# Ten of fourteen mask products of self-attention's second score pass replaced by selects on GpSimd

### Which function is being tuned?

```python
def _block_mask(seq_len):                      # seq_len 256, BLOCK_SIZE 64, NUM_GLOBAL 4
    i = jnp.arange(seq_len)[:, None]
    j = jnp.arange(seq_len)[None, :]
    window = jnp.abs(i - j) <= BLOCK_SIZE // 2
    glob = (i < NUM_GLOBAL) | (j < NUM_GLOBAL)
    return window | glob

q, k, v = proj(Wq, bq), proj(Wk, bk), proj(Wv, bv)         # each (64, 16, 256, 16)
scores = jnp.einsum('bhsd,bhtd->bhst', q, k) * SCALE
scores = jnp.where(_block_mask(S)[None, None], scores, -jnp.inf)
attn = jax.nn.softmax(scores, axis=-1)
out = jnp.einsum('bhst,bhtd->bhsd', attn, v)
...
x = _layernorm(x + _L0_attn_ref(x, ...))       # then cross-attention and the feed-forward part
```

### Which lines change?

In pass two, ten of the 14 units lose their mask product; the scores start their bank themselves, and the probabilities of masked places are set to zero afterwards in SBUF by two GpSimd selects, one for each side of the window. The last four units of the order keep a mask product other than before (mask2). The keys of both pass-two tiles are taken in another rotation (132 to 259 and 4 to 131 of the extended sequence, of which the last four are the global tokens), so that the tile of 256 queries has its global keys on its last four partitions, and the queries' columns begin at 0. The products with v wait for GpSimd's semaphore as well. The lists of all engines are reordered, and GpSimd gets one. The outputs and the residual are now in plain order, so that x1 is stored by one transfer and not three, and the row maxima are written into the stacked q by one transfer and not three, in the cross-attention too.

```diff
-SELF_PE = """s s q0 s e s e q1 s e k0 s e s e wo k1 s e s e s e pv s e s e pv s e s e e pv e nm v pv"""
-SELF_ACT = """q0 e e q1 e p2q k0 e e k1 e p2k e ln e e e e e e e nm"""
-SELF_DVE = """tb s s norm s t2 q0 s q1 s s k0 s k1 s y s s xo s s ta s s v"""
+ON_POOL = (0, 1, 2, 3, 4, 5, 6, 8, 10, 11)
+
+SELF_PE = """s q0 s s q1 e s e s e k0 e s e s k1 s s e wo e e pv e s s e e pv s e s pv s e e v nm pv"""
+SELF_ACT = """q0 e e e q1 e e k0 p2q k1 e e e e p2k e e e ln e e nm"""
+SELF_DVE = """s tb s q0 s norm s s q1 s s t2 s s k0 y k1 s s ta s s s xo v"""
+SELF_POOL = """resid m m m m m p3q m m m p3k m m neg"""
...
-def self_attention(nc, nb, d, heads, xT_in, xr_in, weights, x_out, ident_f, ident_b, mask0, mask1):
+def self_attention(nc, nb, d, heads, xT_in, x_in, weights, x_out, ident_f, ident_b, mask0, mask1, mask2):
...
+
+    key0 = (132, 4)
...
-                    sp.dma_start(xb[attend.slot][:], xr_in[attend.n].rearrange("(t p) e -> p t e", p=P)).then_inc(xb_loaded[attend.slot], 16)
+                    sp.dma_start(xb[attend.slot][:], x_in[attend.n].rearrange("(t p) e -> p t e", p=P)).then_inc(xb_loaded[attend.slot], 16)
...
@@ -247,20 +255,16 @@
                 if end is not None:
                     o = end
                     lone_wait(sp, ready, n_const, (xo_ready, o.count(2, 2)))
-
-                    sp.dma_start(x_out[o.n][4:P + 4], xo[o.slot][:, 0, :]).then_inc(x_stored[o.slot], 16)
-                    sp.dma_start(x_out[o.n][P + 4:sq], xo[o.slot][0:P - 4, 1, :]).then_inc(x_stored[o.slot], 16)
-                    sp.dma_start(x_out[o.n][0:4], xo[o.slot][P - 4:P, 1, :]).then_inc(x_stored[o.slot], 16)
+                    sp.dma_start(x_out[o.n].rearrange("(t p) e -> p t e", p=P), xo[o.slot][:]).then_inc(x_stored[o.slot], 16)
                 if front is not None:
                     f = front
                     lone_wait(sp, ready, n_const, (nmT_ready, f.count(1, 1)))
-                    for p in range(3):
-                        sp.dma_start(qst[f.slot][srows + p:srows + p + 1, :, :],
-                                     nmT[p * heads:(p + 1) * heads, :]).then_inc(nm_loaded[f.slot], 16)
+                    sp.dma_start(qst[f.slot][srows:srows + 3, :, :],
+                                 nmT[:]).then_inc(nm_loaded[f.slot], 16)
 
             run_thirds(sp, nb, step, -3)
             for i in range(3):
-                sp.wait_ge(x_stored[i], 48 * ((nb - i + 2) // 3))
+                sp.wait_ge(x_stored[i], 16 * ((nb - i + 2) // 3))
...
@@ -272,30 +276,43 @@
...
-                    pool.wait_ge(xb_loaded[b.slot], (b.turn + 1) * 16)
-                    nc.gpsimd.tensor_tensor(xb[b.slot][:], xb[b.slot][:],
-                                            b_o[:].unsqueeze(1).broadcast_to([P, qt, d]), ALU.add).then_inc(resid_ready, 1)
-                if new is not None:
-                    third(new, 0)
-                    third(new, 1)
-                if front is not None:
-                    b = front
-                    pool.wait_ge(s_read, b.count(units, units))
-                    wait(pool, nm_done, b.count(1, 0))
-                    nc.gpsimd.tensor_tensor(nm_parts[:, :, 0, :], negmax[:], ones, ALU.mult).then_inc(nm_step, 1)
-                    pool.wait_ge(nm_step, b.count(4, 1))
-                    nc.gpsimd.tensor_tensor(nm_rest[:], negmax[:], nm_parts[:, :, 0, :], ALU.subtract).then_inc(nm_step, 1)
-                    pool.wait_ge(nm_step, b.count(4, 2))
-                    nc.gpsimd.tensor_tensor(nm_parts[:, :, 1, :], nm_rest[:], ones, ALU.mult).then_inc(nm_step, 1)
-                    pool.wait_ge(nm_step, b.count(4, 3))
-                    nc.gpsimd.tensor_tensor(nm_parts[:, :, 2, :], nm_rest[:], nm_parts[:, :, 1, :], ALU.subtract).then_inc(nm_step, 1)
+                for kind, i in numbered(SELF_POOL):
+                    if kind == "resid" and attend is not None:
+                        b = attend
+                        pool.wait_ge(xb_loaded[b.slot], (b.turn + 1) * 16)
+                        nc.gpsimd.tensor_tensor(xb[b.slot][:], xb[b.slot][:],
+                                                b_o[:].unsqueeze(1).broadcast_to([P, qt, d]), ALU.add).then_inc(resid_ready, 1)
+                    elif kind in ("p3q", "p3k") and new is not None:
+                        f = ("p3q", "p3k").index(kind)
+                        pool.wait_ge(p2_ready, new.count(2, f + 1))
+                        nc.gpsimd.tensor_tensor(part[f][2][:], rest[f][:], part[f][1][:], ALU.subtract).then_inc(p3_ready, 1)
+                    elif kind == "m" and attend is not None:
+
+                        b, e = attend, ON_POOL[i]
+                        t, h0, nh, cols = unit(E_ORDER[e])
+                        rows, token = ((P - 4, 132), (P, 4))[t]
+                        pr = probs[E_ORDER[e]][0:rows, :].rearrange("p (h c) -> p h c", c=cols)
+                        after, upto = token + HALF + 1, min(cols, token + rows - HALF - 1)
+                        lone_wait(pool, ready, n_const, (probs_ready, b.count(units, e + 1)))
+                        nc.gpsimd.affine_select(out=pr[:, :, after:cols], in_=pr[:, :, after:cols], compare_op=ALU.is_ge, fill=0.0,
+                                                base=token + HALF - after, pattern=[[0, nh], [-1, cols - after]],
+                                                channel_multiplier=1).then_inc(masked, 1)
+                        lone_wait(pool, ready, n_const, (masked, b.count(2 * len(ON_POOL), 2 * i + 1)))
+                        nc.gpsimd.affine_select(out=pr[:, :, 4:upto], in_=pr[:, :, 4:upto], compare_op=ALU.is_ge, fill=0.0,
+                                                base=4 + HALF - token, pattern=[[0, nh], [1, upto - 4]],
+                                                channel_multiplier=-1).then_inc(masked, 1)
+                    elif kind == "neg" and front is not None:
+                        b = front
+                        pool.wait_ge(s_read, b.count(units, units))
+                        wait(pool, nm_done, b.count(1, 0))
+                        nc.gpsimd.tensor_tensor(nm_parts[:, :, 0, :], negmax[:], ones, ALU.mult).then_inc(nm_step, 1)
+                        pool.wait_ge(nm_step, b.count(4, 1))
+                        nc.gpsimd.tensor_tensor(nm_rest[:], negmax[:], nm_parts[:, :, 0, :], ALU.subtract).then_inc(nm_step, 1)
+                        pool.wait_ge(nm_step, b.count(4, 2))
+                        nc.gpsimd.tensor_tensor(nm_parts[:, :, 1, :], nm_rest[:], ones, ALU.mult).then_inc(nm_step, 1)
+                        pool.wait_ge(nm_step, b.count(4, 3))
+                        nc.gpsimd.tensor_tensor(nm_parts[:, :, 2, :], nm_rest[:], nm_parts[:, :, 1, :], ALU.subtract).then_inc(nm_step, 1)
 
             run_thirds(pool, nb, step)
...
@@ -323,19 +340,19 @@
                 pe.wait_ge(r1_ready, b.count(4, 3))
                 for t in range(qt):
                     for k in range(dk):
-                        last = nc.tensor.matmul(f_bank[0][:, t * d:(t + 1) * d], xT[b.slot][:, k, t * P:(t + 1) * P],
+                        last = nc.tensor.matmul(f_bank[0][:, t * d:(t + 1) * d], xT[b.slot][:, k, key0[t]:key0[t] + P],
                                                 w_v[:, k, :], start=(k == 0), stop=(k == dk - 1))
                 last.then_inc(v_done, 1)
 
-            def scores(bank, u, first, rows, still, moving, order):
+            def scores(bank, u, still, moving):
 
                 t, h0, nh, cols = unit(u)
                 nc.tensor.matmul(bank[:, 0:nh * cols], ident_b[:], (mask0, mask1)[t][:, 0:nh, :], start=True, stop=False,
                                  skip_group_check=True)
                 for i in range(nh):
-                    j = order(h0 + i)
-                    last = nc.tensor.matmul(bank[:, i * cols:(i + 1) * cols], still[0:rows, j, t * P:(t + 1) * P],
-                                            moving[0:rows, j, wide - cols:wide], start=False, stop=True, skip_group_check=True)
+                    j = h0 + i
+                    last = nc.tensor.matmul(bank[:, i * cols:(i + 1) * cols], still[0:srows, j, t * P:(t + 1) * P],
+                                            moving[0:srows, j, wide - cols:wide], start=False, stop=True, skip_group_check=True)
                 return last
 
             def scores_max(b, u):
@@ -343,14 +360,22 @@
                     pe.wait_ge(stacked[0][b.slot], (b.turn + 1) * 96)
                     pe.wait_ge(stacked[1][b.slot], (b.turn + 1) * 96)
                 wait(pe, s_read, b.count(units, u - 1))
-                scores(s_bank[u % 2], u, True, srows, qst[b.slot], kst[b.slot], lambda h: h).then_inc(s_done, 1)
+                scores(s_bank[u % 2], u, qst[b.slot], kst[b.slot]).then_inc(s_done, 1)
 
             def scores_exp(b, e):
                 if e == 0:
-                    pe.wait_ge(nm_loaded[b.slot], (b.turn + 1) * 48)
+                    pe.wait_ge(nm_loaded[b.slot], (b.turn + 1) * 16)
```

(64 more changed lines are left out.)

### Where does the old version spend its time?

How to read it: one execution, slowest core, us unless ns; L and a number is a source line. 1 busy time by engine, 2 the same in 40 slices (tenths; PEclk the granted TensorE clock), 3 DMA queues, 4 the chain that set the end, 5 groups by cost and what they waited for, 6 DMA issues and landing times. The chain is left out here.

```text
span 3469.0 us, 75242 instructions
## 1 busy us (share of the span) xinstructions
PE 3084.8 (89%) x22162; PEld 2127.0 (61%) x22354; DVE 2388.1 (69%) x5422; ACT 1726.1 (50%) x3331; POOL 755.9 (22%) x1022
## 2 busy tenths in 40 slices
PE   5999999999999999995888888888888399899998
PEld 3666666666666666663555666666665244588887
DVE  3666666666666666663777777777777588777776
ACT  2444444444444444442555555555555178644444
POOL 3211112111111121111222222222222044311111
PEclk9999999999999999996888777778888699999999
DMA  6667677676676776753666556566665178655554
GB/s 86 103 100 104 98 98 104 99 103 100 101 102 99 99 103 98 105 84 72 123 124 121 121 122 125 123 126 124 122 122 120 63 270 305 254 182 190 196 188 145
DMA packets 383696, 444.55 MB, mean 128 GB/s; under 512 B 93712, under 2 KB 309904, under 8 KB 383632
## 3 DMA queue, kind: packets, MB, share of 16 engines
q1 hardware_dynamic: 383632, 443.75, 62.3%
HBM read 146.81 MB, written 117.44 MB: 76 GB/s over the span
## 5 line engine op out<-in xcount | busy, mean ns | idle before, releaser
L430 ACT ACTIVATE probs<-bank 128x512 f32<-128x512 f32 (+2 forms) x896 | 509.9, 570 | 321.4 <-PE bank L337 314.9
L333 PE MATMUL bank<-mask,ident_b 128*128 128x512 bf16 (+2 forms) x1600 | 583.6, 368 | 67.5 <-DVE negmax L475 40.9
L475 DVE TENSOR_REDUCE negmax<-bank 128x2 f32<-128x512 f32 (+2 forms) x896 | 557.1, 645 | 59.0 <-PE bank L337 58.4
L1400 PE MATMUL bank_f<-w2q,hq 128*128 128x256 f32 x2048 | 444.0, 380 | 7.0 <-ACT hq L1415 7.0
L1400 PEld LDWEIGHTS bank_f<-w2q,hq 128*128 128x128 f32 x2048 | 390.3, 191 | 60.4 <-ACT hq L1415 7.1
L959 DVE TENSOR_REDUCE negmax<-bank 128x4 f32<-128x480 f32 x512 | 325.7, 648 | 129.7 <-PE bank L775 129.4
L905 ACT ACTIVATE probs<-bank 120x512 f32<-120x512 f32 x512 | 290.4, 593 | 246.7 <-PE bank L786 243.3
L786 PE MATMUL bank<-qst,kst 99*120 99x256 bf16 x1024 | 249.4, 346 | 109.0 <-DMA qst<-nmT 108.6
L337 PE MATMUL bank<-kst,qst 96*128 96x256 bf16 (+1 forms) x2048 | 333.0, 253 | 13.3 <-issue 9.9
L337 PE MATMUL bank<-qst,kst 99*128 99x256 bf16 (+1 forms) x2048 | 332.3, 253 | 3.9 <-issue 0.2
L333 PEld LDWEIGHTS bank<-mask,ident_b 128*128 128x128 bf16 x1792 | 172.7, 96 | 196.0 <-DVE negmax L475 95.6
(11 more groups left out here) (166 smaller groups left out, 5027.5 us busy)
## 6 DMA issues: line engine op xcount, KB each, us to landing
hidden_scratch<-hid SPq DMA_DIRECT2D x96, 512.0 KB, 2.7
back<-hidden_scratch SPq DMA_DIRECT2D x96, 512.0 KB, 5.2
qst<-part0q SPq DMA_DIRECT2D x192, 130.0 KB, 3.8
kst<-part0k SPq DMA_DIRECT2D x192, 130.0 KB, 4.5
qst<-part0q SPq DMA_DIRECT2D x192, 128.0 KB, 3.8
xT<-in_xT SPq DMA_DIRECT2D x64, 260.0 KB, 2.8
qst<-part1q SPq DMA_DIRECT2D x128, 130.0 KB, 5.0
kst<-part1k SPq DMA_DIRECT2D x128, 130.0 KB, 5.7
```

Source lines behind the costliest of these rows:

```text
L333: nc.tensor.matmul(bank[:, 0:nh * cols], ident_b[:], (mask0, mask1)[t][:, 0:nh, :], start=True, stop=False, skip_group_check=True)
L430: nc.scalar.activation(probs[u][:], e_bank[i % 2][:, 0:nh * cols], ACT.Exp, scale=float(dh) ** -0.5).then_inc(probs_ready, 1)
L475: nc.vector.tensor_reduce(negmax[:, t, h0:h0 + nh], s_bank[i % 2][:, 0:nh * cols].rearrange("p (h k) -> p h k", k=cols), AX.X, ALU.max, ne ...
L1400: last = nc.tensor.matmul(banks[2 + c.parity][:, t * d:(t + 1) * d], hq[j % 2][:, i, t * P:(t + 1) * P], w2q[:, 2 * j + i, :], start=(j + ...
```

### How long did it take before?

| | before |
|---|---|
| time, median of three runs | 3468.25 us |
| time of the profiled execution | 3470.79 us |
| span of the profile | 3469.0 us |
| TensorE busy | 3084.8 us (89%) |
| VectorE busy | 2388.1 us (69%) |
| ScalarE busy | 1726.1 us (50%) |
| GpSimd busy | 755.9 us (22%) |
| mean granted TensorE clock | 0.919 |

### What happened to the run time?

Change in run time: -5.9%.

The kernel after takes 3264.28 us (3261.97 to 3265.68 in four runs) where before took 3468.27: a ratio of 0.9412, with an interval of 0.9396 to 0.9428.

What follows compares the result with a forecast made beforehand. TensorE was taken to bound the self-attention: 3468 us less 140 for ten mask products gives 3328, plus 32 lost in waits, perhaps a few us back from the single transfer. Predicted 3357 us, range 3315 to 3435.

Steps and rivals of the forecast that it cites:

- All on the bounding engine; nothing else becomes the limit: Self-attention: TensorE, busy 1246 of 1300 us, bounds; the removed products' 140 us all count, giving 3328 us without another limit.
- lack of slack: Self-attention order: a maximum and unmasked exponential pair holds TensorE 0.66 us, about one VectorE maximum's 0.645; products with v await GpSimd.
- The ten products, 140 us: Self-attention: ten of a batch's 28 mask products leave TensorE, 2.18 us a batch, 140 us over 64 batches.
- The selects, some 10 us a batch of GpSimd: Self-attention: selects take some 10 to 11 us a batch with handshakes; with the present 4.6, GpSimd fits, 15 of 22 us.
- A quarter of the products' gain, 32 us, lost in new waits: Self-attention: new waits on VectorE maxima and GpSimd lose 0.5 us a batch, 32 us in all.
- "A few us" from the single transfer of the maxima: Cross-attention: matmuls idle 109 us, nearly all on the maxima's transfer; one transfer for three may give a few us back.
- The clock as the way to a slower kernel: Self-attention: new waits pull TensorE's clock down to 0.83, 26.4 us a batch, ending near 3620 us; slower had chance 0.13.

### Why was the prediction wrong: the right direction, half of the size?

The kernel went from 3468 to 3264 us, 204 us, where 111 were forecast.

- **"All on the bounding engine; nothing else becomes the limit": wrong at both ends.** TensorE, busy 96% of the self-attention, was taken as full, so that a batch could only fall by its work. But 54 of 1300 us were idle, 1.0 us a batch, and short gaps behind matmuls do not show as idle. With the three new lists alone, and every mask product kept, the kernel before took 3397.3 us for 3467.8, a batch of the self-attention 22.73 us for 23.96, and TensorE was busy 1100.00 of 1100 us. A reordering worth 71 us was given no gain in the sum, and its lack of slack was priced as a loss.
- **The ten products, 140 us: right on the engine, not in the time.** They hold TensorE for 2.18 us a batch. With the new order in place, taking them out without putting selects in brought the batch from 22.68 to 21.43 us (3322.6 to 3244.7 us), 1.25 us. TensorE then waits for another thing: the way of k's third part, from the last projection of k over ScalarE, VectorE, ScalarE and GpSimd to a transfer that lands after 5.7 us.
- **The selects, some 10 us a batch of GpSimd: right** (9.4 measured), and GpSimd had room for them. Without them the kernel took 3244.7 us for 3264.3, so they cost 20 us as GpSimd's list stands. With all of them kept, and only the addition to the residual moved to the end of that list, the kernel took 3245.6 us, so a better place for the addition wins the 20 us back; the kernel with neither selects nor an early addition was not measured.
- **A quarter of the products' gain, 32 us, lost in new waits: too small.** Of the 2.18 us a batch 0.90 came (22.68 to 21.78), so 1.28 were lost where 0.5 were forecast: 0.93 stay out without any select, and 0.35 come with the selects. It does not show in the total, since the self-attention fell by 2.18 us a batch, by chance the very number of the products: 1.23 from the order, 0.05 from the rest of the layout, 1.25 from the products, less 0.35 for the selects.
- **"A few us" from the single transfer of the maxima: the other large miss.** It is worth about 70 us, all of it in the cross-attention, where a batch went from 17.04 to 15.93 us. With the three transfers put back there the kernel took 3334.8 us for 3264.3, and with the single transfer alone the kernel before took 3401.7 for 3470.5. I looked at TensorE's 109 us of waiting, and not at what else an early landing changes: in the transfer queue three issues took 1.83 us and one takes 0.78, and TensorE's granted clock rose from 0.80 to 0.93.
- **The clock as the way to a slower kernel: did not come.** The granted clock of the self-attention stayed at 1.00, and that of the cross-attention rose.

The main cause, in numbers: of 204 us, some 71 are the new order (undone waits of TensorE), some 70 the single transfer in the cross-attention, some 78 the products, less 20 for the selects; that makes 199. The mask products of the change's name, with their price on GpSimd, are 58 of the 204.

That the single transfer carries the cross-attention's gain is shown both ways. By what path is not. The queue's issue became 1.05 us shorter and the batch 1.11 us, which is read from the traces; no other issue was taken out. Eight filler products a batch ahead of TensorE's wait raised the granted clock from 0.80 to 0.94, and the time fell by 7 us only; but they held TensorE for 3.04 us where the wait was 1.77, and so delayed ScalarE and the queue by a new wait of 1.9 us a batch. In the kernel before, five batches at a clock of 0.88 took 16.43 us each and five at 0.80 took 17.05. So the clock may be part of it. That k's third part sets the self-attention's batch now is read from a loop that closes (21.2 of 21.4 us) and from the run without selects; a k that lands earlier was not tried.

### What carries over to other kernels?

An engine that is busy 96% of a stage can still give 5% by order alone: price the idle share by batch, and compare the distance between starts with the same pair elsewhere, since short gaps hide in the recorded times. Count the issues of a transfer queue that lies in the loop: merging three small transfers that cost 0.6 us each was worth 70 us here, and moving ten matmuls a batch away 58. Check an experiment's own side effects in its trace: filler work that outlasts the wait it should fill tells little. And when work is taken from the bounding engine, look for the loop that is next, through splits, queues and landings, before all of it is booked as gain.

### What did the hardware show beside it?

- **VectorE slowed down by GpSimd.** The scaling of the outputs, with both inputs in SBUF, took 422 ns before and 773 in the mean after, 1.99 us for two where GpSimd's addition to the residual, which reads SBUF, ran at the same time and 0.76 where the addition began only as they ended. It took 672 ns with the selects left out, and 421 with all of them kept and the addition moved to the end of the list. The 128x512 maxima, read from PSUM, took 678 ns before and after. The Trainium skill ("SBUF — State Buffer", section "Who interferes with whom") says that a VectorE instruction with two SBUF inputs contends with a GpSimd instruction that reads SBUF, and that one with at most one SBUF input, outside the 2-port modes, does not. Both halves agree with these rows.
- **A clock that follows the waits.** Before, in the cross-attention, TensorE stood 1.77 us waiting for the maxima, and behind it the pair of 256-column matmuls held it for about 0.42 us where it is 0.22 at the full granted clock (start, us; 2011.86 to 2012.28 is one pair):

```profile
2010.53 0.68 PE L786 MATMUL bank<-qst,kst 99*120 99x256 bf16 x2 [1.77 <-DMA qst<-nmT]
...
2011.86 0.64 PE L786 MATMUL bank<-qst,kst 99*120 99x256 bf16 x2
2012.28 0.61 PE L775 MATMUL bank<-kst,qst 96*128 96x120 bf16 x4
```

The Trainium skill ("TensorE: Matmul & The Clock Gate", section "Part 1: The HAM clock gate") has the engine at 1.2 GHz when idle and 2.4 when busy; the factor of two agrees. What it costs here is not settled: in the kernel before, batches at a granted clock of 0.88 took 16.43 us and others at 0.80 took 17.05, but with filler products and a clock of 0.94 a batch took 16.98.
- **Selects in f32.** On 438 elements in 124 partitions one took 564 ns, on 182 elements 368 ns, so 0.77 ns an element more and some 0.23 us fixed.
